# The loop's prologue in another order on all engines, and a conversion moved within the loop

## What was changed

In the fold stage the low part of each block (blk_lo) is computed by VectorE after its third tile of statistics, and no longer by GpSimd. In the prologue the four a_low go from GpSimd to VectorE, TensorE runs its value chunks ahead of the adapter chunks, and the constant row and log_rel come early, the constant's second copy by DMA. ScalarE converts M's chunks 1 to 3 ahead of tile 0 and 4 to 7 within it; VectorE's m_low 3 to 7 stand within tile 0. In the loop ScalarE's narrow_x (x in fp16) stands behind the query's copies.

```diff
--- before.py
+++ after.py
@@ -667,18 +667,10 @@
         def row_lo(b, q, i):
             var_lo(pool, v, tile_of(b, q), q, (i + q) % 2)
 
-        def split(b, i):
-            ready = b + 1 if isinstance(b, int) else pool.snap(b + 1)
-            pool.wait_ge(s["bhi_ready"], ready)
-            pool.tensor_tensor(blk_lo[:, i], blk_raw[:], f(blk_hi[:, i]), ALU.subtract
-                               ).then_inc(s["blo_ready"], 1)
-
         def one(b, i, last=False):
 
             row_lo(b, 1, i)
             row_lo(b, 2, i)
-            if not last:
-                split(b + 1, 1 - i)
             row_lo(b, 3, i)
             row_lo(b, 4, i)
             if not last:
@@ -729,6 +721,10 @@
         def one(b, i, evac, beside=None):
             for q in range(PER):
                 var_stats(dve, spacer, g, v, tile_of(b, q), (i + q) % 2)
+                if q == 2 and (not isinstance(b, int) or b + 1 < NB):
+                    dve.wait_ge(s["bhi_ready"], b + 2)
+                    dve.tensor_tensor(blk_lo[:, 1 - i], blk_raw[:], f(blk_hi[:, 1 - i]), ALU.subtract
+                                      ).then_inc(s["blo_ready"], 1)
                 if beside is not None:
                     beside(b, q)
             dve.wait_ge(s["evac_hi_ready"], b + 1)
@@ -764,10 +760,12 @@
         dve.wait_ge(g["base_in"], 64)
         dve.wait_ge(s["k_right"], KC)
         dve.memset(spacer, 0.0).then_inc(s["c_chain"], 1)
-        with dve.Fori(0, KC // 2) as j:
+        with dve.Fori(0, KC // 2 - 1) as j:
             b = j * 2 + LBLK
             one(b, 0, evac_m(b), const_step)
             one(b + 1, 1, evac_m(b + 1), const_step)
+        one(NB - 2, 0, evac_m(NB - 2), const_step)
+        one(NB - 1, 1, evac_m(NB - 1), const_step)
 
     return {"sp": sync, "act": scalar, "pool": gpsimd, "pe": tensor, "dve": vector}
 
@@ -968,11 +966,11 @@
         load_lora_a(0)
         load_lora_a(1)
         load_x(0, 0)
-        for p in range(2):
-            sp.dma_start(b["out_sb"][:, p, :], t["wu1_t"][:, p, :]).then_inc(moved[p], 16)
         sp.dma_start(wr, t["wr"]).then_inc(s["router_in"], 16)
         sp.dma_start(keys[:], t["keys_t"]).then_inc(s["router_in"], 16)
         sp.dma_start(logrel, t["log_rel"]).then_inc(s["router_in"], 16)
+        for p in range(2):
+            sp.dma_start(b["out_sb"][:, p, :], t["wu1_t"][:, p, :]).then_inc(moved[p], 16)
         sp.dma_start(b["probs"][:], t["wq_t"][:, 0:NSLOT]).then_inc(s["wq_in"], 16)
         sp.dma_start(b["logits"][:], t["wq_t"][:, NSLOT:]).then_inc(s["wq_in"], 16)
         sp.wait_ge(s["a_split"], 1)
@@ -980,19 +978,22 @@
         sp.wait_ge(s["a_split"], 2)
         load_lora_a(3)
         sp.dma_start(b["gates"][:, 0:3], t["gate_params"]).then_inc(s["row_in"], 16)
+        sp.wait_ge(s["router_split"], 1)
+        for row, src in ((BOT, logrel_hi), (BOT + 1, logrel_lo)):
+            for h in range(2):
+                sp.dma_start(f(b["router_b"][row:row + 1, h * NSLOT:(h + 1) * NSLOT]), f(src)
+                             ).then_inc(s["logrel_placed"], 16)
         sp.wait_ge(s["cleared"], 1)
         load_conditions(0, 0)
         sp.dma_start(b["bu1"][:], t["bu1"]).then_inc(s["row_in"], 16)
         sp.dma_start(b["wu2"][:], t["wu2"]).then_inc(s["row_in"], 16)
         sp.dma_start(b["wvd_t"][:], t["wvd_t"]).then_inc(s["av_in"], 16)
         load_x(1, 1)
+        sp.wait_ge(s["const_placed"], 1)
+        sp.dma_start(f(b["rhs_c"][2 * RANK:BOT + 1:BOT - 2 * RANK, 1, :]),
+                     f(b["rhs_c"][2 * RANK:BOT + 1:BOT - 2 * RANK, 0, :])).then_inc(s["const_placed"], 16)
         sp.wait_ge(s["wu_split"], 1)
         sp.dma_start(av_t, t["av_t"]).then_inc(s["av_in"], 16)
-        sp.wait_ge(s["router_split"], 1)
-        for row, src in ((BOT, logrel_hi), (BOT + 1, logrel_lo)):
-            for h in range(2):
-                sp.dma_start(f(b["router_b"][row:row + 1, h * NSLOT:(h + 1) * NSLOT]), f(src)
-                             ).then_inc(s["logrel_placed"], 16)
         load_x(2, 0)
         load_conditions(1, 1)
         sp.wait_ge(s["wa_ready"], 1)
@@ -1076,35 +1077,36 @@
         a_high(1)
         act.wait_ge(s["lvu_ready"], 1)
         act.activation(b["lv_ln"][:], b["lv_u"][:], ACT.Ln).then_inc(s["ln_ready"], 1)
+        act.wait_ge(s["const_done"], 1)
+        act.wait_ge(s["const_cleared"], 1)
+        for row in (2 * RANK, BOT):
+            last = act.copy(b["rhs_c"][row:row + 1, 0, :], pm_ps[row:row + 1, :])
+        last.then_inc(s["const_hi_ready"], 1)
+        act.wait_ge(s["powers_ready"], 1)
+        split_x(0, 0)
         for p in range(2):
             act.wait_ge(moved[p], 16)
         act.copy(wu_groups(0), wu_raw()).then_inc(s["wu_hi_ready"], 1)
-        act.wait_ge(s["powers_ready"], 1)
-        split_x(0, 0)
         m_high(0)
-        m_high(1)
-        a_high(2)
         act.wait_ge(s["wq_in"], 32)
         act.copy(wq_groups(0, 0), wq_raw(0))
         act.copy(wq_groups(1, 0), wq_raw(1)).then_inc(s["wu_hi_ready"], 1)
-        m_high(2)
+        a_high(2)
         a_high(3)
-        for k in range(3, KC):
+        for k in range(1, 4):
             m_high(k)
         act.wait_ge(s["wa_mm_done"], KC // 2)
         narrow_x(0, 0)
-        act.wait_ge(s["powers_ready"], 2)
-        act.wait_ge(s["const_done"], 1)
-        act.wait_ge(s["const_cleared"], 1)
-        for row in (2 * RANK, BOT):
-            for p in range(2):
-                last = act.copy(b["rhs_c"][row:row + 1, p, :], pm_ps[row:row + 1, :])
-        last.then_inc(s["const_hi_ready"], 1)
-
-        act.wait_ge(s["v_mm_ready"], 1)
-        act.copy(b["rhs_a"][:], out_ps[:]).then_inc(s["va_ready"], 1)
         act.wait_ge(s["gates_ready"], 1)
         act.wait_ge(s["logrel_placed"], 64)
+        act.wait_ge(s["powers_ready"], 2)
+
+        def beside_first():
+
+            for k in range(4, KC):
+                m_high(k)
+            act.wait_ge(s["v_mm_ready"], 1)
+            act.copy(b["rhs_a"][:], out_ps[:]).then_inc(s["va_ready"], 1)
 
         def step(n, p):
             if has_old(n):
@@ -1120,9 +1122,10 @@
                 act.wait_ge(s["s1a_done"], n + 1)
                 act.activation(b["pa_hi"][:, p, :], pa_ps[:, 0:PAW], ACT.Identity, scale=x_unscale(n)
                                ).then_inc(s["pa_hi_ready"], 1)
+                if not has_old(n):
+                    beside_first()
             if not isinstance(n, int) or n + 1 < NT:
                 split_x(n + 1, 1 - p)
-                narrow_x(n + 1, 1 - p)
             if has_old(n):
                 act.wait_ge(s["out_done"], n)
                 act.wait_ge(moved[1 - p], arrived(n - 1, 1 - p, 16))
@@ -1131,7 +1134,9 @@
                 act.wait_ge(s["qt_done"], n + 1)
                 act.copy(b["q_a"][:], misc_ps[:, 0:P])
                 act.copy(b["q_b"][0:BOT, :], misc_ps[0:BOT, 0:P]).then_inc(s["qt_ready"], 1)
-
+            if not isinstance(n, int) or n + 1 < NT:
+                narrow_x(n + 1, 1 - p)
+            if has_new(n):
                 act.wait_ge(s["z_ready"], n + 1)
                 act.activation(b["z2"][:], b["z"][:], ACT.Square, scale=0.044715 ** 0.5
                                ).then_inc(s["z2_ready"], 1)
@@ -1179,16 +1184,7 @@
             pool.tensor_tensor(b["x16_lo"][:, p, :], b["xt"][:, p, :], b["x16_hi"][:, p, :], ALU.subtract
                                ).then_inc(s["x16_lo_ready"], 1)
 
-        def a_low(i):
-            pool.wait_ge(s["a_hi_ready"], i + 1)
-            pool.tensor_tensor(a_part(i, 1), la_raw[:, i % 2], f(a_part(i, 0)), ALU.subtract
-                               ).then_inc(s["a_split"], 1)
-
-        a_low(0)
-        a_low(1)
         split_x(0, 0)
-        a_low(2)
-        a_low(3)
         narrow_x(0, 0)
 
         def step(n, p):
@@ -1231,24 +1227,22 @@
             c = slice(h * HALF, (h + 1) * HALF)
             last = pe.matmul(pm_ps[:, c], g["ones"][:], g["const_part"][:, c], start=True, stop=True)
         last.then_inc(s["const_done"], 1)
-        v_chunks((2, 3))
+        v_chunks((2,))
         pe.wait_ge(s["sq_ready"], 1)
         pe.matmul(mix_ps[:, 0:2 * NT + 1], g["ones"][:], g["sq"][:], start=True, stop=True
                   ).then_inc(s["sq_mm_done"], 1)
-        wa_chunks(0)
-        v_chunks((4,))
-        wa_chunks(1)
-        v_chunks((5,))
+        v_chunks((3, 4, 5))
         pe.wait_ge(s["router_in"], 48)
         pe.matmul(score_ps[0:BOT, 0:2 * BOT], wr[:, 0:BOT], wr, start=True, stop=True
                   ).then_inc(s["router_mm_done"], 1)
-        wa_chunks(2)
-        v_chunks((6,))
-        wa_chunks(3)
-        v_chunks((7,))
+        v_chunks((6, 7))
+        wa_chunks(0)
+        wa_chunks(1)
         pe.wait_ge(s["wtw_ready"], 1)
         pe.matmul(score_ps[:, 2 * BOT:2 * BOT + NSLOT], wtw, keys[0:BOT, :], start=True, stop=True
                   ).then_inc(s["router_mm_done"], 1)
+        wa_chunks(2)
+        wa_chunks(3)
 
         def value_operand():
 
@@ -1336,7 +1330,7 @@
```

(43 more changed lines are left out.)

## The computation

```python
h   = einsum("bct,bcd->bdt", x, W[cond])          # 16 matrices of 64x64, one picked per sample; x: 128 x 64 x 1024
q   = h @ Wq.T
rs  = (q @ Wr.T) @ (keys @ Wr.T).T / sqrt(48) + log_rel
top = top_k(rs, 8)                                # of 256 slots
w   = softmax(q @ keys.T / sqrt(64) + log_rel, over top)
aux = (w @ values[top]) @ Wvd.T @ Wvu.T
lv  = log1p(var(h))
u   = clip(0.5 * lv / (mean(lv) + 1e-6) + 2.5 * sigmoid(gelu(h @ Wu1.T + bu1) @ Wu2.T + bu2), 0, 5)
gate = sigmoid(g1 * clip((u - 0.5) / 1.5, 0, 1) + gb); gate = where(gate < 0.05, 0, gate)
x1  = x + h + gate * aux
y   = x1 @ Wc.T + bc + (x1 @ A[lora].T) @ B[lora].T       # a low-rank adapter picked per sample
out = x1 + y @ Wb.T + bb + 0.5 * sum_e(irfft of (y @ enc.T) @ (coefs*mask)_e)
```

## Where the time went without the edit

| | |
|---|---|
| median of 3 runs | 1598.87 us |
| profiled execution | 1596.17 us, span 1594.4 us |
| TensorE busy | 1544.5 us (97%) |
| VectorE busy | 765.9 us (48%) |
| ScalarE busy | 818.6 us (51%) |
| GpSimd busy | 549.0 us (34%) |
| mean granted TensorE clock | 0.990 |

### Profiler output for the unedited kernel

How to read it: one execution, slowest core, us unless ns; L and a number is a source line. 1 busy time by engine, 2 the same in 40 slices (tenths; PEclk the granted TensorE clock), 3 DMA queues, 4 the chain that set the end, 5 groups by cost and what they waited for, 6 DMA issues and landing times.

```text
span 1594.4 us, 27438 instructions
## 1 busy us (share of the span) xinstructions
PE 1544.5 (97%) x7676; PEld 1044.4 (66%) x7676; DVE 765.9 (48%) x2523; ACT 818.6 (51%) x1597; POOL 549.0 (34%) x288
## 2 busy tenths in 40 slices
PE   7898999779999999999999999999999999999998
PEld 3577777456666666666666666666666666666665
DVE  4655777764444444444444444444444444444443
ACT  4566666545554444455454445544445555555542
POOL 3676888512222222222222222222222222222220
PEclk9999999989999999999999999999999999999999
DMA  9576554523232232222332233322222222222221
GB/s 338 192 235 216 177 187 147 166 71 88 89 89 87 87 89 89 89 89 89 91 95 90 87 89 97 91 88 87 87 87 87 87 87 87 87 87 89 89 71 51
DMA packets 160288, 176.47 MB, mean 111 GB/s; under 512 B 104654, under 2 KB 123041, under 8 KB 160138
## 3 DMA queue, kind: packets, MB, share of 16 engines
q1 hardware_dynamic: 157058, 165.74, 34.0%
q10 hardware_dynamic: 3208, 10.48, 2.0%
HBM read 136.49 MB, written 39.32 MB: 110 GB/s over the span
## 4 chain that ended last, share of the span: by engine, by line
PE 81%; POOL 7%; issue 5%; DVE 2%; DMA 2%; SPq 1%; ACT 1%; ACTq 0%; POOLq 0%; DVEq 0%
PE pair L1352 42%; PE pair L83 7%; PE pair L85 7%; PE pair L84 7%; PE pair L1313 6%; POOL v_lo L237 6%; PE pair L1321 6%; PE pair L1287 2%; PE pair L1374 1%; PE pair L1373 1%; DMA v_x<-in_x 1%; PE pair L1381 1%; POOL blk_lo L673 1%; DVE m_lo L1403 1%; PE pair L1302 1%
## 5 line engine op out<-in xcount | busy, mean ns | idle before, releaser
L1173 POOL TENSOR_TENSOR t_narrow<-t_a_raw,t_narrow 128x256 fp32r<-128x256 f32 x64 | 46.7, 730 | 907.9 <-ACT t_xt_hi L1056 907.9
L1352 PE MATMUL pair<-m_hi,t_x_hi 128*128 128x512 f16 x1024 | 306.8, 381 | 0.0
L1352 PE MATMUL pair<-m_lo,t_x_hi 128*128 128x512 f16 x1024 | 305.5, 380 | 0.0
L1352 PE MATMUL pair<-m_hi,t_x_lo 128*128 128x512 f16 x1024 | 305.0, 380 | 0.0
L83 PE MATMUL pair<-t_narrow,t_xt_hi 128*128 128x352 f32 x512 | 191.1, 373 | 0.0
L237 POOL TENSOR_TENSOR v_lo<-v_x,v_hi 128x1024 fp32r<-128x1024 f32 x64 | 158.7, 2486 | 71.9 <-ACT v_hi L231 71.9
L1352 PEld LDWEIGHTS pair<-m_lo,t_x_hi 128*128 128x128 f16 x1024 | 100.4, 98 | 121.4 <-issue 1.1
L1352 PEld LDWEIGHTS pair<-m_hi,t_x_lo 128*128 128x128 f16 x1024 | 100.4, 98 | 121.4 <-issue 1.1
L85 PE MATMUL pair<-t_narrow,t_xt_lo 128*128 128x352 f32 x512 | 168.3, 329 | 0.0
L84 PE MATMUL pair<-t_narrow,t_xt_hi 128*128 128x352 f32 x512 | 168.3, 329 | 0.0
L1174 POOL TENSOR_TENSOR t_xt_lo<-t_xt,t_xt_hi 128x1024 fp32r<-128x1024 f32 x64 | 150.6, 2353 | 0.0
(11 more groups left out here) (241 smaller groups left out, 2924.1 us busy)
## 6 DMA issues: line engine op xcount, KB each, us to landing
v_x<-in_x SPq DMA_DIRECT2D x64, 512.0 KB, 3.5
t_xt<-in_x_t SPq DMA_DIRECT2D x64, 512.0 KB, 3.2
out<-t_out_sb SPq DMA_DIRECT2D x64, 512.0 KB, 2.7
t_rhs_b<-bk_hi SPq DMA_DIRECT2D x256, 64.0 KB, 2.3
t_a_raw<-in_lora_a SPq DMA_DIRECT2D x128, 64.0 KB, 2.8
t_bd<-w_kinds SPq DMA_DIRECT2D x128, 64.0 KB, 2.3
t_rhs_c<-bk_lo SPq DMA_DIRECT2D x128, 64.0 KB, 2.2
blk_raw<-in_left_blocks ACTq DMA_DIRECT2D x10, 512.0 KB, 4.2
```

The lines of the kernel that those rows point to most:

```text
L1352: last = pe.matmul(pm_ps[:, c], lhs, m[:, k, c], start=a, stop=z)
```

## Measured

Run time stayed within half a per cent, down by 0.32%.

Changed, the kernel takes 1593.73 us, the median of 15 runs (1587.12 to 1595.89), against 1598.87 us before, again of 15 (1593.65 to 1600.45). The ratio is 0.9968, 95% interval 0.9955 to 0.9981: 5.1 us faster, between 3.0 and 7.2 us. The forecast was 1588.5 us.

What follows compares the result with a forecast made beforehand. TensorE was taken to bound the loop, with slack in the fold and prologue ahead of it. 5 us from the fold plus 5.5 from the prologue gave 10.5 us off 1598.9: 1588.5 us, range 1581 to 1595.5.

Steps and rivals of the forecast that it cites:

- The loop, counted as nothing: In the loop TensorE is always busy and GpSimd's x16_lo stays behind xt_lo, so rounding x later gains nothing.
- The fold, 5 us for blk_lo off GpSimd: In the fold, blk_lo on VectorE removes TensorE's ten short waits for GpSimd's v_lo, 5.3 us, counted as 5 us.
- That the fold's long wait might stay: In the fold, TensorE's longest wait for v_lo, 3.4 us, may have another cause and stay.
- The prologue, 5.5 us: In the prologue and tile 0, a shorter VectorE chain, less a new wait, ends tile 0 some 5.5 us sooner.
- Tile 0's first eviction: ScalarE's eviction of tile 0's first product, at 330.58 us before, comes at 316 us, 14 us sooner.
- That over half of the earlier eviction comes back as a wait for the mean's scale: In tile 0, m_lo 3 to 7 and wa_split delay norm_var; TensorE's wait takes back over half of 14 us.
- The way to the other side: VectorE's statistics come 1 us late in 11 blocks, tile 0 waits away its gain: about 1610 us; slower 0.05.

## Review

### Why the prediction was half right

The main cause of the measured 5.1 us is the prologue. With the fold put back as it was and the rest of the change kept, the kernel took 1593.89 us against 1599.28 us of the kernel before beside it: 5.4 us, all of it without the fold's part. From the fold's end to tile 0's transposes it then took 56.0 us, 61.5 us before, and the 63 tiles behind them took 1246.0 us in both. In the prologue of the changed kernel TensorE's waits for a_low and pa_lo fell from 16.9 to 3.4 us, and a new wait of 9.3 us took most of that back. Which of the prologue's moves brought how much wasn't tried. The forecast was 10.5 us, 5 from the fold and 5.5 from the prologue, and the time lies within its range; the direction was right and the size twice too large.

- **The loop, counted as nothing: held.** TensorE ran 5945 matmuls from 440 to 1580 us, 5944 before, and had no idle time in either. That GpSimd's x16_lo would stay where it was held only roughly: in a tile at 809 us it starts 0.3 us ahead of VectorE's t_arg, which before ran beside the end of GpSimd's xt_lo. VectorE was busy about 80 us longer over these 1140 us, off the path.
- **The fold, 5 us for blk_lo off GpSimd: the step that failed.** It said that moving blk_lo to VectorE removes TensorE's ten short waits for v_lo, 5.3 us. Eight of them remained, 3.8 us, and the fold fell by 1.2 us only, from 209.7 to 208.5 us. What the step left out is ScalarE. In ScalarE's program order the next block load stands ahead of the next block's first v_hi, and that load waits for blk_lo. On GpSimd blk_lo was done 1.2 us before ScalarE issued the load, which waited for nothing; on VectorE it comes later. ScalarE idled up to 4.3 us in a block, v_hi came late, v_lo after it, and TensorE waited again. With this load moved behind that v_hi, and nothing else, M's blocks came 18.0 to 18.2 us apart instead of 18.7 to 19.0, one short wait of 0.4 us was left, and the fold took 204.4 us, 5.3 us less than before. So the ten waits could be removed, as the step counted; that the fold then gained 5.3 us is in part luck, as the waits for v_lo fell by 4.5 us and the profile names no wait for the rest. The Trainium skill, "PSUM — Partial Sum Buffer", section "Engine vs sequencer instructions", says that ScalarE's queue is strictly first in, first out. The trace agrees: the v_hi behind the waiting load didn't start during these 4.3 us.
- **That the fold's long wait might stay: held.** It measured 3.4 us before and after, and 3.8 us with the load moved. Its cause wasn't tried.
- **The prologue, 5.5 us: held.** From the fold's end to tile 0's transposes it went from 61.5 to 56.8 us, 4.7 us. The same prologue took 56.0 us with the fold put back and 53.7 us with the load moved, so its size is known to a few us only. Tile 0's first eviction was forecast at 316 us, 29 us behind the fold's end, and came 27.5 us behind it (43.6 us before).
- **That over half of the earlier eviction comes back as a wait for the mean's scale: held.** The eviction came 16.1 us sooner behind the fold's end and tile 0's transposes 4.7 us. TensorE stood 9.3 us ahead of tile 0's scores, a wait that the profile puts down to no engine, and which ended 0.1 us behind the scale. With the scale computed ahead of the four m_low it stood 2.8 us, tile 0's transposes came 5.5 us sooner, and the kernel took 1589.21 us.
- **The way to the other side**, in which VectorE's statistics come late by 1 us in each block, didn't happen: VectorE took 1.7 to 2.9 us for a block's blk_lo, but TensorE shows no wait for its statistics, and with the load moved, where VectorE does the same work, a block of M is 0.5 to 0.7 us shorter than before.

The profiled spans, 1594.4 and 1593.8 us, would have shown none of this. Their untouched setup differs by 4.2 us, at a granted clock of 0.99 before and 0.87 after between 40 and 80 us. Why the clock differed there is open; the timed gain of 5.1 us agrees with fold and prologue alone, 5.9 us.

### What to carry to other kernels

When an instruction moves to another engine, follow its semaphore to every waiter and see what stands behind the wait in that engine's program order: here a prefetch that must wait for the moved result held back an unrelated conversion, and one call moved down brought the gain that was counted for the fold. Compare stretches between landmarks, not spans, when the effect is smaller than the spread of untouched stages. What only a later step needs can be moved into the first tile, but the value for which the bottleneck engine waits soonest goes ahead of the bulk work there.

### What the runs showed of the hardware

- VectorE's t_arg, which reads two 128x256 tensors from SBUF, took 0.68 us on average in the loop before and 2.14 us after. In a tile of the changed kernel it ran beside GpSimd's x16_lo and ended with it to within 0.3 us:

```profile
809.48 2.13 POOL L1184 TENSOR_TENSOR t_x_lo<-t_xt,t_x_hi 128x1024 f16<-128x1024 f32 x1 [0.31 <-ACT t_x_hi L1062]
...
809.76 2.14 DVE L1551 SCALAR_TENSOR_TENSOR t_arg<-t_z 128x256 f32<-128x256 f32 x1 [2.32 <-ACT t_z L1141]
```

- The Trainium skill, "SBUF — State Buffer", section "Who interferes with whom", says that a VectorE instruction with two SBUF inputs contends with a GpSimd instruction that reads SBUF, that the shared port pair is an exclusive lock, and that the order of issue decides who blocks. The trace agrees: GpSimd started 0.28 us earlier and kept its 2.13 us, and t_arg took 2.14 us.
- Two VectorE instructions of 64 columns took 1.85 and 2.04 us beside GpSimd's in the kernel that computes the mean's scale first, and 0.25 and 0.20 us in the changed kernel, where GpSimd was idle. The same four m_lo took 9.28 us in the changed kernel, 7.42 with the fold put back, 5.33 with the load moved, and 4.86 with the scale first, where GpSimd ran nothing beside them. So a stretch in which both engines work has a length that one profile doesn't fix.
